# Second attention of a fused transformer block: two unread matmuls of ones ahead of each pair of column scores

## The chip, the cores and the metric

The kernel runs on one core of one Trainium2 chip. The metric is device time in microseconds (us), here that of the one core. The engines are named as the profile names them: PE is TensorE's matmuls, PEld its weight loads, DVE is VectorE, ACT is ScalarE, POOL is GpSimd, SP is SyncE, which issues most DMAs. The granted clock of TensorE has two levels, 1.2 GHz (0.50 in the rows) and 2.4 GHz (1.00); a number between them is a mean over a stretch.

## What is computed

A latent attention block is followed by a small transformer block with its own causal attention and a mixture of experts. The part that matters here is the second attention: 4 batches of 16 heads (64 in all), 1024 positions, head size 16.

```python
scores = jnp.einsum('bhqd,bhkd->bhqk', q, k) / jnp.sqrt(jnp.float32(hd))
causal = jnp.tril(jnp.ones((s, s), bool))
scores = jnp.where(causal, scores, jnp.finfo(scores.dtype).min)
attn = jax.nn.softmax(scores, axis=-1)
o = jnp.einsum('bhqk,bhkd->bhqd', attn, v)
```

The first attention has the same form with a head size of 32.

## The kernel before

The stages follow one another: composed weights, latent projections, attention `a1`, a stage between (projection, norm, new q, k and v), attention `a2`, a stage after, routing, experts, combination. `attention` (L1517) is one function for both.

**Tiling.** The 64 heads go in 16 groups of 4 (`GROUP`, `GROUPS`). q and k stand in SBUF with the head's dimension on the partitions, split into a high and a low part, as float32r. `depth` is three times the head size, since three products of high and low parts are summed in one matmul: 96 rows in `a1`, 48 in `a2`. `together` is 1 in `a1` and 2 in `a2`: there two heads share a tile of 128 partitions, the even one from partition 0, the odd one from partition 64, so matmuls of an even and an odd head use different row halves of the PE array.

**Two passes over the scores.** `row_scores` makes scores with queries on the partitions, in 24 pieces of two heads a group (tile `a_r`, four PSUM banks), and VectorE reduces them to the row maxima. `column_scores(g, s)` (L1747) makes them once more with keys on the partitions (tile `a_st`, three PSUM banks, bank `s % 3`); two further rows (`depth + 2`, so 98 and 50) subtract the maximum. ScalarE turns each into exponentials (`a_p`, L1716), POOL cuts the diagonal ones (L1627), and `value_products` (L1760) multiplies them with v (`a_o`, fp32, all 128 rows, four heads side by side in 32 columns each).

**Order.** A group has 12 units of four steps, one for each head: `s = 4 * u + h`. Column widths of the units (`column_width`) are 512, 384, 256, 128, then 512 five times, 384, 256, 128; their sum is 4608. In the hand-made order, TensorE issues step s, then the row scores of the next groups that `PIECES_AFTER[s]` lists, and after the last step of unit u the value products of unit u - 2. In units 0 and 1 these are the last two units of the group before, 256 and 128 columns wide. `turn_output` and `turn_maxima` are transposes on TensorE. TensorE's instructions run in this order, so a waiting one holds up all behind it.

**Waits.** ScalarE adds one to `p_ready` with each exponential. A column score of step N (counted through all groups) waits until the exponential of step N - 3 has ended, since that one read the same bank:

```python
if STEPS * g + s >= 3:
    pe.wait_ge(p_ready, STEPS * g + s - 2)
```

Of the kernel before, what the change touches and what calls it, by code (L numbers as in the profile page):

```python
# [9 lines left out]
BF16 = mybir.dt.bfloat16  # L10
# [6 lines left out]
P = 128  # L17
B, T, C = 4, 1024, 256
H, HD, L = 16, 16, 32
# [174 lines left out]
def renew_semaphores(nc, sems):  # L194


    nc.clear_and_free_semaphores(sems)
    sems.clear()
    nc.all_engine_barrier()
# [1231 lines left out]
STEPS = GROUP * UNITS  # L1431
# [15 lines left out]
def column_width(u):  # L1447
    qc, j, q0 = COLUMNS[u]
    return 512 * (qc + 1) - q0
# [64 lines left out]
    return piece, maxima, output  # L1514


def attention(nc, t, name, cst, mask, qk, vs, part_rows, scale, os, xs=None):  # L1517


    FILLS = 8  # L1520
    if xs is not None:
        zeros = t.sbuf(f"{name}_zeros", [P, TILES * C // FILLS])
        blank, filled = t.sem(f"{name}_blank"), t.sem(f"{name}_filled")
    together = P // (4 * part_rows)
# [3 lines left out]
    ps_st = [t.psum(f"{name}_st{n}", [P, 512]) for n in range(3)]  # L1528
# [19 lines left out]
    r_ready, r_free, st_ready, p_ready, masked, pv_done = (  # L1548
        t.sem(f"{name}_" + n) for n in ("r_ready", "r_free", "st_ready", "p_ready", "masked", "pv_done"))
# [8 lines left out]
    def part_of(w, g, h, first, rows):  # L1558
        n, base = place_of(g, h)
        return stack[w][n][base + first:base + first + rows]  # L1560
# [11 lines left out]
    with nc.Block() as block:  # L1572
# [149 lines left out]
        def _(pe):  # L1722
# [24 lines left out]
            def column_scores(g, s):  # L1747
                u, h = divmod(s, GROUP)
                qc, j, q0 = COLUMNS[u]
                width = column_width(u)  # L1750
                if g == 0 and s == 0:
                    pe.wait_ge(ones_in, 16 * SETS * GROUP)
                if s == 0:
                    pe.wait_ge(mrow_in[g % SETS], 16 * 2 * GROUP * (g // SETS + 1))
                if STEPS * g + s >= 3:
                    pe.wait_ge(p_ready, STEPS * g + s - 2)
                nc.tensor.matmul(ps_st[s % 3][:, 0:width], part_of(1, g, h, 0, depth + 2)[:, j * P:(j + 1) * P],  # L1757
                                 part_of(0, g, h, 0, depth + 2)[:, q0:q0 + width], start=True, stop=True).then_inc(st_ready, 1)
# [39 lines left out]
            for g in range(GROUPS):  # L1798
                for s in range(STEPS):
                    if s in TURN_AT and g >= TURN_AT[s]:  # L1800
                        turn_output(g - TURN_AT[s], TURN_AT[s])
                    column_scores(g, s)
                    for n in PIECES_AFTER[s]:
                        G, k = piece_ahead(g, n)
                        if G < GROUPS:
                            row_scores(G, k)
                        if n == MAXIMA_AFTER and g + 1 < GROUPS:
                            turn_maxima(g + 1)
                    u, h = divmod(s, GROUP)
                    if h == GROUP - 1:  # L1810
                        if u >= 2:
                            value_products(g, u - 2)
                        elif g > 0:
                            value_products(g - 1, UNITS - 2 + u)
# [5 lines left out]
def build(nc, a, outs):  # L1820
    internal = lambda name, shape, dt=F32: nc.dram_tensor(name, shape, dt, kind="Internal").ap()
    qk = [[internal(f"{w}_{hl}", [NH, 2 * HD, T]) for hl in ("high", "low")] for w in "qk"]
    vs = internal("v_rows", [NH, P, KB * 2 * HD])
    os = internal("attended", [NH // 4 * 2, P, 4, 4 * HD])
    x1, n1, h = (internal(n, [B, T, C]) for n in ("x1", "n1", "h_rows"))
    xs, ys = (internal(n, [TILES * P, C]) for n in ("sorted_rows", "expert_rows"))
    sems = []
    with ExitStack() as whole:
        t = outer = Tools(nc, whole, sems)
        cst = {"block": t.sbuf("constants", [P, WIDTH["block"]])}  # L1830
        mask = t.sbuf("mask", [P, 512])
        wout = t.sbuf("w_out1", [P, 2, C])
        cout = t.sbuf("bias_out1", [P, C])
        masked = t.sem("masked")
        with nc.Block() as block:
            @block.gpsimd
            def _(pool):
                nc.gpsimd.memset(mask[:, :], 0.0).then_inc(masked, 1)
                pool.wait_ge(masked, 1)

                nc.gpsimd.affine_select(out=mask[:, 384:512], in_=mask[:, 384:512], compare_op=ALU.is_ge, fill=MASKED, base=0,
                                        pattern=[[-1, P]], channel_multiplier=1)
        with ExitStack() as ctx:
            t = Tools(nc, ctx, sems)
            cst["latent"] = t.sbuf("latent_constants", [P, WIDTH["latent"]])
            rope = t.sbuf("rope", [P, 2, T])
            wlat = t.sbuf("w_latent", [P, CC, 2, 2, 2, P])
            blat = t.sbuf("b_latent", [P, 2, 2, 2])
            with ExitStack() as inner:
                compose_weights(nc, Tools(nc, inner, sems), {which: a[which] for which in PACKS}, cst, a["rope"], rope, wlat, blat, wout, cout)  # L1850
            with ExitStack() as inner:
                latent_projections(nc, Tools(nc, inner, sems), a["x"], cst, rope, wlat, blat, qk, vs)
        with ExitStack() as ctx:
            attention(nc, Tools(nc, ctx, sems), "a1", cst, mask, qk, vs, 2 * HD, float(L) ** -0.5, os)
        renew_semaphores(nc, sems)
        with ExitStack() as ctx:
            between_attentions(nc, Tools(nc, ctx, sems), a["x"], os, cst, wout, cout, x1, n1, qk, vs)
        with ExitStack() as ctx:
            attention(nc, Tools(nc, ctx, sems), "a2", cst, mask, qk, vs, HD, float(HD) ** -0.5, os, xs)
        renew_semaphores(nc, sems)  # L1860
        logits = outer.sbuf("logits", [P, TT, E])
        weight = outer.sbuf("weight", [P, TT, 2])
        place = outer.sbuf("place", [P, 2, TT], U32)
        tile_expert = outer.sbuf("tile_expert", [P, TILES // 2, 4], mybir.dt.int32)
        with ExitStack() as ctx:
            after_attentions(nc, Tools(nc, ctx, sems), n1, os, cst, h, logits)
        with ExitStack() as ctx:
            route(nc, Tools(nc, ctx, sems), cst, logits, weight, place, tile_expert)
        with ExitStack() as ctx:
            e = Tools(nc, ctx, sems)  # L1870
            w1s = [e.sbuf("w1_high", [P, E, CC, F], FP16), e.sbuf("w1_low", [P, E, CC, F], BF16)]
            w2s = [e.sbuf("w2_high", [P, E, F // P, C], FP16), e.sbuf("w2_low", [P, E, F // P, C], BF16)]
            bb = [e.sbuf("bb1", [P, E, F // P]), e.sbuf("bb2", [P, E, C])]
            with ExitStack() as inner:
                scatter_and_split(nc, Tools(nc, inner, sems), h, place, xs, a["w1"], a["w2"], w1s, w2s, [a["bb1"], a["bb2"]], bb)
            with ExitStack() as inner:
                experts(nc, Tools(nc, inner, sems), cst, xs, ys, tile_expert, bb, w1s, w2s)
        with ExitStack() as ctx:
            combine(nc, Tools(nc, ctx, sems), cst, weight, place, ys, h, x1, outs["out"])
# [23 lines left out]
```

## Time and profile before

| | us |
|---|---|
| three runs | 2742.04, 2734.96, 2726.13 |
| median | 2734.96 |
| profiled execution | 2727.19 |
| its span, first to last instruction | 2725.5 |

The span is that of the profiled execution and stands 1.7 us below its time. The page cuts it into 40 slices of 68 us each: the first attention lies in slices 6 to 13, the second in slices 18 to 28, the experts in slices 31 to 38. Where a window over a stretch is given, its busy times are in us with the number of instructions in brackets, and the granted clock is the mean over the stretch. Matmuls are pipelined and their ends are modelled, so a busy share near 1 does not say that the array does useful work all the time.

### The profile page before, as it was taken

The numbers are of one execution on the slowest core, as the hardware profiler recorded it, in microseconds if no ns is written. First come the engines' busy times: TensorE is split into PE (matmuls) and PEld (weight loads), VectorE is DVE, ScalarE is ACT, GpSimd is POOL, SyncE is SP. The second block draws the span as 40 slices with busy tenths as digits, with TensorE's granted clock in tenths as the row PEclk, the third lists the DMA queues.
The fourth block names the chain that finished last, engine by engine and source line by source line (L and its number), as shares of the span: only waits on it lengthen the run. The fifth ranks groups of instructions, "written<-read, shape, count | busy, mean of one in ns | idle before, by whom it ended". The sixth has DMA issues, their size and how long they took to land. (4 is left out here: it accounts for less than half of the span.)

```text
span 2725.5 us, 44399 instructions
## 1 busy us (share of the span) xinstructions
PE 2106.4 (77%) x13288; PEld 1265.2 (46%) x13289; DVE 1583.9 (58%) x4585; ACT 1048.0 (38%) x2498; POOL 335.1 (12%) x425
## 2 busy tenths in 40 slices
PE   5888399999998655539999999997601999999900
PEld 3444155555554444314444444434501778787800
DVE  3888387888873333357666666633633444444469
ACT  0111046666666111106555555552122333333300
POOL 0000101111111000011111111110075000000072
PEclk8999679999999877758666666667755999999955
DMA  3666845555550466553343232303276111111172
GB/s 115 177 186 182 183 107 129 130 125 120 118 118 13 125 158 162 153 94 95 85 104 87 74 69 52 58 10 102 85 249 208 39 38 38 38 38 38 33 233 79
DMA packets 337239, 289.41 MB, mean 106 GB/s; under 512 B 192160, under 2 KB 286368, under 8 KB 335568
## 3 DMA queue, kind: packets, MB, share of 16 engines
q1 hardware_dynamic: 327120, 256.63, 36.9%
q0 software_dynamic: 8064, 26.42, 2.8%
q10 hardware_dynamic: 1920, 4.72, 0.9%
q8 instruction: 65, 1.06, 0.2%
q14 instruction: 70, 0.57, 0.1%
HBM read 166.88 MB, written 119.54 MB: 105 GB/s over the span
## 5 line engine op out<-in xcount | busy, mean ns | idle before, releaser
L1716 ACT ACTIVATE a_p<-a_st 128x512 f32<-128x512 f32 (+3 forms) x1536 | 675.4, 493 | 520.0 <-PE a_st L1757 506.6
L1757 PE MATMUL a_st<-a_q,a_k 98*128 98x512 f32 (+7 forms) x1536 | 584.0, 447 | 22.1 <-ACT a_p L1716 8.8
L1733 PE MATMUL a_r<-a_k,a_q 48*128 48x512 f32 (+7 forms) x1536 | 482.8, 448 | 132.8 <-DMA a_k<-k_high 92.3
L1645 DVE CUSTOM_DVE_ANT_0 a_kept<-a_r,mask 128x128 f32<-128x128 f32 (+3 forms) x1024 | 455.9, 486 | 186.3 <-PE a_r L1733 181.5
L1757 PEld LDWEIGHTS a_st<-a_q,a_k 98*128 98x128 f32 (+1 forms) x1536 | 310.6, 223 | 318.1 <-ACT a_p L1716 186.6
L1774 PE MATMUL a_o<-a_p,a_v 128*32 128x512 f32 (+3 forms) x3072 | 396.7, 596 | 0.0
L1648 DVE TENSOR_REDUCE a_mx<-a_r 128x1 f32<-128x512 f32 x512 | 329.4, 685 | 104.3 <-PE a_r L1733 102.2
L1733 PEld LDWEIGHTS a_r<-a_k,a_q 96*128 96x128 f32 (+1 forms) x1536 | 282.0, 229 | 222.2 <-DMA a_k<-k_high 93.1
L1627 POOL TENSOR_SCALAR_AFFINE_SELECT a_p<-a_p 128x512 f32<-128x512 f32 x256 | 163.0, 637 | 1067.0 <-ACT a_p L1716 1067.0
L1159 PE MATMUL ex_h<-ex_xh,w_high 128*128 128x128 f16 x1152 | 247.4, 226 | 0.1
L1159 PE MATMUL ex_h<-ex_xl,w_high 128*128 128x128 bf16 x1152 | 240.4, 220 | 0.0
L1159 PE MATMUL ex_h<-ex_xh,w_low 128*128 128x128 f16 x1152 | 240.1, 220 | 0.0
L1218 ACT ACTIVATE ex_gelu<-ex_h,bb 128x128 f32<-128x128 f32 x576 | 164.7, 368 | 157.7 <-PE ex_h L1159 157.5
L1252 DVE CAST ex_ah<-ex_gelu 128x512 f16<-128x512 f32 x144 | 61.5, 427 | 209.8 <-ACT ex_gelu L1218 209.6
L1173 PE MATMUL ex_y<-w_high,ex_ah 128*128 x576 | 157.1, 273 | 0.2
L1173 PE MATMUL ex_y<-w_low,ex_ah 128*128 x576 | 157.0, 272 | 0.0
L1173 PE MATMUL ex_y<-w_high,ex_al 128*128 x576 | 156.9, 272 | 0.0
L1159 PEld LDWEIGHTS ex_h<-ex_xh,w_high 128*128 x1152 | 111.6, 97 | 53.2 <-issue 2.0
L1146 PE MATMUL ex_x<-constants,ex_xc 128*128 128x128 f32 x144 | 30.1, 292 | 134.0 <-DMA ex_xc<-sorted_rows 129.0
L1323 POOL DMA_INDIRECT co_y<-expert_rows,place x64 | 65.1, 1017 | 523.7 <-PEq L1314 504.5
L483 PE MATMUL lp_pair<-lp_xT,w_latent 128*128 128x512 f32 x256 | 116.8, 605 | 0.7 <-ACT lp_xT L434 0.7
L1671 DVE RECIPROCAL a_recip<-a_r 128x16 f32<-128x16 f32 x64 | 16.5, 258 | 172.9 <-PE a_r L1789 172.9
(182 smaller groups left out, 2419.6 us busy)
## 6 DMA issues: line engine op xcount, KB each, us to landing
a_v<-v_rows SPq DMA_DIRECT2D x128, 128.0 KB, 4.6
sw<-w_dram SPq DMA_DIRECT2D x16, 1024.0 KB, 5.5
a_q<-q_high SPq DMA_DIRECT2D x120, 128.0 KB, 3.8
a_k<-k_high SPq DMA_DIRECT2D x120, 128.0 KB, 4.2
sorted_rows<-a_zeros POOLq DMA_DIRECT2D x8, 1152.0 KB, 5.5
ex_xc<-sorted_rows SPq DMA_DIRECT2D x72, 128.0 KB, 2.0
expert_rows<-ex_yc SPq DMA_DIRECT2D x72, 128.0 KB, 1.7
q_high<-lp_out SPq DMA_DIRECT2D x32, 256.0 KB
```

What stands on the lines that cost most here:

```text
L483: last = nc.tensor.matmul(ps_pair[r % 2][e][:, :], wlat[:, cc, w, e, g, :], xT[:, half, cc, :], start=(cc == 0), stop=(cc == CC - 1))
L1159: last = nc.tensor.matmul(ps_h[par][half][:, f, :], w1s[w][:, bass.ds(e, 1), cc, fc * P:(fc + 1) * P].rearrange("p a f -> p (a f)"), a[:, ...
L1173: last = nc.tensor.matmul(ps_y[par][:, :], a[:, par, fc, :], w2s[w][:, bass.ds(e, 1), fc, :].rearrange("p a n -> p (a n)"), start=(fc == 0 ...
L1218: nc.scalar.activation(act_f[:, par, fc, :], ps_h[par][half][:, f, :], ACT.Gelu_apprx_tanh, bias=bb1[:, bass.ds(e, 1), fc:fc + 1].rearrang ...
L1323: nc.gpsimd.indirect_dma_start(y[:, ck * NT + j, e, :], None, ys, bass.IndirectOffsetOnAxis(place[:, e, ck * NT + j:ck * NT + j + 1], 0)). ...
L1627: nc.gpsimd.affine_select(out=corner, in_=corner, compare_op=ALU.is_ge, fill=0.0, base=0, pattern=[[0, GROUP], [1, P]], channel_multiplier ...
L1645: nc.vector.tensor_tensor_reduce(kept[:, n % BANKS, 0:width], scores, mask[:, 512 - width:512], 1.0, 3 * MASKED, ALU.add, ALU.max, best).t ...
L1648: nc.vector.tensor_reduce(best, scores, AX.X, ALU.max).then_inc(r_free, 1)
L1716: nc.scalar.activation(prob[:, h, u % KEPT, 0:width], ps_st[s % 3][:, 0:width], ACT.Exp, scale=scale).then_inc(p_ready, 1)
L1733: return nc.tensor.matmul(ps[e][:, 0:width], part_of(0, g, h, 0, depth)[:, qt * P:(qt + 1) * P], part_of(1, g, h, 0, depth)[:, k0 * P:k0 * ...
L1757: nc.tensor.matmul(ps_st[s % 3][:, 0:width], part_of(1, g, h, 0, depth + 2)[:, j * P:(j + 1) * P], part_of(0, g, h, 0, depth + 2)[:, q0:q0 ...
L1774: last = nc.tensor.matmul(ps_o[32 * h:32 * h + 32, 512 - width:512], vh[:, g % SETS, h, j, :], prob[:, h, u % KEPT, 0:width], start=(j == ...
```

## The change

A tile `flat` of 128x512 bf16 is filled with ones by a memset at the start of the program. In the second attention alone (`together == 2`), ahead of each even head's column score, TensorE issues two matmuls of ones with ones, as wide as the scores: the first on rows 0 to 63 into the bank of the even score, the second on rows 64 to 127 into the bank of the odd one. Nobody reads their results; the scores that follow overwrite them. To make both banks free, the wait moves: the pair waits for the exponential of step N - 2 (N is the even step), and the odd step has no wait of its own. In the first attention the wait is as before.

```diff
+                if together == 2 and h % 2 == 0:
+                    if STEPS * g + s >= 2:
+                        pe.wait_ge(p_ready, STEPS * g + s - 1)
+                    for e in range(2):
+                        rows = slice(64 * e, 64 * e + 64)
+                        nc.tensor.matmul(ps_st[(s + e) % 3][:, 0:width], flat[rows, 0:P], flat[rows, 0:width], start=True, stop=True)
-                if STEPS * g + s >= 3:
+                elif together == 1 and STEPS * g + s >= 3:
                     pe.wait_ge(p_ready, STEPS * g + s - 2)
...
+        flat = t.sbuf("flat", [P, 512], BF16)
...
+                nc.gpsimd.memset(flat[:, :], 1.0)
                 nc.gpsimd.memset(mask[:, :], 0.0).then_inc(masked, 1)
```

How TensorE's order changes is seen at two places. The first is the beginning of a group of the second attention, units 0 and 1, between the value products of 384 and of 128 columns; `a2_st0` to `a2_st2` are the three banks of column scores, `a2_r0` to `a2_r3` those of row scores, and q4 and q5 the tiles of the even and the odd pair of heads. Before:

```order
L1774 MATMUL a2_o<-a2_p,a2_v 32x384 x4
L1757 MATMUL a2_st0<-a2_q4,a2_k4 128x512
L1733 MATMUL a2_r3<-a2_k0,a2_q0 128x512
L1733 MATMUL a2_r0<-a2_k0,a2_q0 128x512
L1757 MATMUL a2_st1<-a2_q4,a2_k4 128x512
L1733 MATMUL a2_r1<-a2_k0,a2_q0 128x384
L1733 MATMUL a2_r2<-a2_k0,a2_q0 128x384
L1757 MATMUL a2_st2<-a2_q5,a2_k5 128x512
L1733 MATMUL a2_r3<-a2_k0,a2_q0 128x512
L1733 MATMUL a2_r0<-a2_k0,a2_q0 128x512
L1757 MATMUL a2_st0<-a2_q5,a2_k5 128x512
L1774 MATMUL a2_o<-a2_p,a2_v 32x256 x4
```

The same place of the changed kernel, from the first column score on:

```order
L1760 MATMUL a2_st0<-flat 128x512
L1760 MATMUL a2_st1<-flat 128x512
L1763 MATMUL a2_st0<-a2_q4,a2_k4 128x512
L1733 MATMUL a2_r3<-a2_k0,a2_q0 128x512
L1733 MATMUL a2_r0<-a2_k0,a2_q0 128x512
L1763 MATMUL a2_st1<-a2_q4,a2_k4 128x512
L1733 MATMUL a2_r1<-a2_k0,a2_q0 128x384
L1733 MATMUL a2_r2<-a2_k0,a2_q0 128x384
L1760 MATMUL a2_st2<-flat 128x512
L1760 MATMUL a2_st0<-flat 128x512
L1763 MATMUL a2_st2<-a2_q5,a2_k5 128x512
```

Nothing changes places: two rows are put in front of each even score, ahead of the row scores that follow it. The second place is the end of unit 1 on TensorE, where no row scores stand between the last steps. Before:

```order
L1757 MATMUL a2_st2<-a2_q4,a2_k4 128x384
L1757 MATMUL a2_st0<-a2_q5,a2_k5 128x384
L1757 MATMUL a2_st1<-a2_q5,a2_k5 128x384
L1774 MATMUL a2_o<-a2_p,a2_v 32x128 x4
L1757 MATMUL a2_st2<-a2_q4,a2_k4 128x256
```

And in the changed kernel:

```order
L1763 MATMUL a2_st2<-a2_q4,a2_k4 128x384
L1760 MATMUL a2_st0<-flat 128x384
L1760 MATMUL a2_st1<-flat 128x384
L1763 MATMUL a2_st0<-a2_q5,a2_k5 128x384
L1763 MATMUL a2_st1<-a2_q5,a2_k5 128x384
L1780 MATMUL a2_o<-a2_p,a2_v 32x128 x4
L1760 MATMUL a2_st2<-flat 128x256
L1760 MATMUL a2_st0<-flat 128x256
L1763 MATMUL a2_st2<-a2_q4,a2_k4 128x256
```

The scores of the second pair of heads now follow each other behind the ones, and a further pair of ones stands right behind the value product.

## Rows read from the trace of the kernel before

**Rows 1.** The page, busy tenths in 40 slices, and granted clock.

```profile
PE   5888399999998655539999999997601999999900
...
DVE  3888387888873333357666666633633444444469
ACT  0111046666666111106555555552122333333300
...
PEclk8999679999999877758666666667755999999955
```

**Rows 2.** Windows, first to last exponential: second attention, then first.

```profile
core 0: us, PE busy (x) PEld busy (x) DVE busy (x) ACT busy (x) POOL busy (x), PEclk, DMA share, GB/s
1221.08:1852.23 631.15, 594.43 (x3125) 264.50 (x3127) 383.70 (x1294) 350.62 (x799) 84.82 (x135) 0.67 0.31 69
367.86:877.07 509.21, 500.91 (x3130) 283.96 (x3133) 379.99 (x1294) 350.89 (x799) 80.89 (x127) 0.99 0.49 111
```

**Rows 3.** Windows, second attention: units 5 to 0 and 1 to 4, both levels.

```profile
1234.47:1257.39 22.92, 20.31 (x141) 8.66 (x137) 19.18 (x65) 15.17 (x34) 3.09 (x5) 1.00 0.15 53
1293.41:1302.15 8.74, 8.23 (x68) 3.94 (x64) 6.38 (x25) 5.99 (x18) 2.54 (x4) 1.00 0.63 174
1341.09:1374.82 33.73, 32.17 (x141) 14.06 (x137) 19.94 (x65) 15.87 (x33) 3.25 (x6) 0.50 0.16 54
1328.25:1341.09 12.84, 12.84 (x68) 6.28 (x65) 6.28 (x24) 6.54 (x17) 2.31 (x4) 0.50 0.97 157
1328.25:1374.82 46.57, 45.01 (x205) 20.34 (x201) 26.22 (x88) 22.41 (x50) 5.57 (x10) 0.50 0.38 82
```

**Rows 4.** Windows of value products (a_o) alone, around one fall and rise.

```profile
core 0: us, PE busy (x) PEld busy (x) ACT busy (x), PEclk, DMA share, GB/s
1397.35:1409.98 12.63, 5.05 (x40) 0.79 (x40) 0.00 (x0) 0.99 0.05 15
1409.98:1414.72 4.74, 0.71 (x13) 0.16 (x9) 0.00 (x0) 1.00 0.85 306
1414.72:1428.70 13.98, 5.75 (x40) 0.99 (x40) 0.59 (x1) 0.50 0.78 141
1428.70:1435.31 6.61, 2.00 (x12) 0.20 (x8) 0.59 (x1) 0.51 0.00 0
```

**Rows 5.** Timeline of PE at 1.00: start, length, instruction, count, idle time before.

```profile
1397.83 0.61 PE L1757 MATMUL a_st<-a_q,a_k 50*128 50x512 f32 x2
...
1400.31 0.40 PE L1757 MATMUL a_st<-a_q,a_k 50*128 50x512 f32 x1
...
1401.52 0.50 PE L1757 MATMUL a_st<-a_q,a_k 50*128 50x512 f32 x1
1402.05 0.50 PE L1733 MATMUL a_r<-a_k,a_q 48*128 48x512 f32 x2
1402.39 0.39 PE L1757 MATMUL a_st<-a_q,a_k 50*128 50x512 f32 x1
1402.71 1.07 PE L1774 MATMUL a_o<-a_p,a_v 128*32 128x512 f32 x8
...
1412.09 0.50 PE L1733 MATMUL a_r<-a_k,a_q 48*128 48x512 f32 x2 [0.97 <-DVE a_mx L1648]
```

**Rows 6.** Timeline of ACT, the same unit: four exponentials of 512 columns.

```profile
1398.02 2.06 ACT L1716 ACTIVATE a_p<-a_st 128x512 f32<-128x512 f32 x4 [2.87 <-PE a_st L1757]
```

**Rows 7.** Waits in 1234.47:1257.39: who for whom, total us, times, longest.

```profile
ACT a_p L1716 <- PE a_st L1757: 7.7, 12, 1.4
PEld a_st L1757 <- ACT a_p L1716: 4.8, 8, 0.8
PEld a_r L1733 <- DVE a_mx L1648: 3.4, 4, 1.4
DVE a_mx L1648 <- PE a_r L1733: 2.5, 4, 1.2
PE a_r L1733 <- DVE a_mx L1648: 2.0, 3, 1.0
```

**Rows 8.** Timeline at the start of the program.

```profile
0.83 0.53 POOL L1838 MEMSET mask<- 128x512 f32 x1 [0.29 <-POOLq L1897]
...
2.18 0.40 SPq L220 DMA_DIRECT2D latent_constants<-latent_dram  x1
```

More of the change, by code:

```diff
@@ L1514, in number_events, with attention @@
     return piece, maxima, output
-def attention(nc, t, name, cst, mask, qk, vs, part_rows, scale, os, xs=None):
+def attention(nc, t, name, cst, mask, flat, qk, vs, part_rows, scale, os, xs=None):
     FILLS = 8
@@ L1853, in build @@
         with ExitStack() as ctx:
-            attention(nc, Tools(nc, ctx, sems), "a1", cst, mask, qk, vs, 2 * HD, float(L) ** -0.5, os)
+            attention(nc, Tools(nc, ctx, sems), "a1", cst, mask, flat, qk, vs, 2 * HD, float(L) ** -0.5, os)
         renew_semaphores(nc, sems)
@@ L1858, in build @@
         with ExitStack() as ctx:
-            attention(nc, Tools(nc, ctx, sems), "a2", cst, mask, qk, vs, HD, float(HD) ** -0.5, os, xs)
+            attention(nc, Tools(nc, ctx, sems), "a2", cst, mask, flat, qk, vs, HD, float(HD) ** -0.5, os, xs)
         renew_semaphores(nc, sems)
```

## The prediction

> **What bounds the kernel now.** I read the slices of the page first [rows 1]: TensorE is at 9 tenths busy in both attentions, but its granted clock is at 9 tenths or more in slices 7 to 13 (first attention) and at 6 to 8 tenths in slices 19 to 27 (second). Then the two stages as windows [rows 2], each from its first to its last exponential: 509.21 us at a granted clock of 0.99 against 631.15 us at 0.67. They issue the same matmuls in the same order, some 3130 recorded each; the scores of the first read 98 and 96 rows of the array, those of the second 50 and 48. VectorE (384 us) and ScalarE (351 us) are far from full in the second. So TensorE's rate and the chains through it set this stage, and two thirds of it run at the lower of the two clock levels (1.2 GHz, 0.50 in the rows; 1.00 is 2.4 GHz).
>
> The price of the lower level is read from equal work at both levels [rows 3]. The units 5 to 11 of a group with unit 0 of the next take 22.92 us at 1.00 and 33.73 us at 0.50; units 1 to 4 take 8.74 and 12.84 us. A group of 12 units is therefore **31.66 us at 2.4 GHz and 46.57 us at 1.2 GHz** (the last row of the group is such a whole group). With 0.67 granted, 34% of the time was at the high level: 631.15 x (0.34/31.66 + 0.66/46.57) = 15.7 groups' worth, for 16 groups of which the last has less work. I use 15.7 below.
>
> What the engine did before the clock moved stands in [rows 4]: through a stretch with 40 records of value products (all 128 rows in use) it stayed at 1.00; through the next 4.74 us, with 13 records of narrow value products for 0.71 us and otherwise half-height scores, it was still 1.00 and then fell to 0.50; it came back after a stretch with wide value products and the transposes of the output. The thin stretch is where scores of 48 and 50 rows stand almost alone. I counted over the rows of all 16 groups that the falls inside the loop come at such thin places: around units 0 to 2, or in unit 6. That is the mechanism on which the change depends.
>
> **The change, part by part.** (1) *The ones.* Each group gets 24 pairs of matmuls, 2 x 4608 columns a side. What a column costs in a stream: two half-height 512-column matmuls on the same rows take 0.61 us where one takes 0.39 or 0.40 [rows 5], so 0.22 us for 512, 0.43 ns a column. Two on different rows together take 0.50 us, as long as one alone (the x2 row at 1402.05 against 1401.52 in [rows 5]). The pair of ones lies on different rows, so a pair costs one stream: 9216 x 0.43 ns = **4.0 us a group** at 1.00, 7.9 us at 0.50. No row has a 64-row bf16 matmul; bounds are 0 (it lies in an idle gap) and two streams, 8 us. I take one stream, since the fp32r rows of the same height are nearest.
>
> (2) *The moved wait.* The even score now waits for the exponential two before it, not three. Before, the third score of a unit could be issued ahead of the first exponential's end. Now, after that end, come the wake-up (0.05 us, from the timeline's starts), the ones (0.22), and the score alone (0.50), so ScalarE's third exponential starts some 0.8 us after the first ends, where the spacing in [rows 6] is 0.49 (four in 2.06 us). It then ends 1.4 us after the first. Queued behind the waiting TensorE instruction are the odd score, the row scores for VectorE and the value product. The value product itself starts about 0.7 us after the first exponential's end; it lasts 1.0 us at 512 columns, so the next unit's ones find their exponential done. With 256 or 128 columns it lasts 0.55 or 0.3 us and the exponential is late by 0.2 to 0.45 us. Four of 12 units are so (0, 1, 4, 5): **1.1 us a group**. The odd score loses its wait, which the even one now has.
>
> (3) *What hides it.* In the 22.92 us of [rows 7] TensorE waited 2.0 us for VectorE's reductions, and VectorE was busy 19.18 us [rows 3]; in unit 0 there is another 0.97 us [rows 5]. About **2.0 us a group** of the added streaming falls into such waits; the rest is on the path. At 1.00 a group is then 31.7 + 4.0 + 1.1 - 2.0 = **34.8 us**, at 0.50 it is 46.6 + 7.9 + 1.1 - 2.6 = 53 us.
>
> (4) *The clock.* Weighted with the share of the rows that they use, the ones are 9216 columns at half height, twice: as much as 9216 full columns, beside some 18400 of value products (4608 x 4 passes) and as many half-height equivalents of scores: a quarter more. They stand in every unit, so also in the thin ones: units 0 and 1 get 1024 and 768. The second attention's array work per time moves most of the way to the first's, which is at 0.99. I expect the clock to hold nearly always, with about 15% of the stage at 0.50: the stage enters at 0.50 as before, and a short fall in perhaps every other group. Then 15.7 / (0.85/34.8 + 0.15/53) = **576 us**, in place of 631: 55 us less.
>
> (5) *The rest.* One memset of 128x512 in front of the mask's; the mask's own took 0.53 us, ahead of the first load at 2.18 us [rows 8], so at most +0.5 us. The first attention takes its old branch: nothing. The row scores ahead of the second attention's first exponential have no ones: nothing. Its 768 added instructions (two matmuls for each of 384 pairs) stand on TensorE alone; no DMA and no queue of SP is moved, and POOL's masking and the stores only follow later or earlier with the exponentials.
>
> Sum against the profiled execution: 2727.2 (span 2725.5) - 55 + 0.5 = 2673. The median of the three runs, 2735, lies 8 us above it and they spread over 16 us. A stage that changes clock at different moments would do that; with a steadier clock I expect little of it to stay, and put the forecast at **2675 us**.
>
> **A rule against it.** The Trainium skill (TensorE: Matmul & The Clock Gate, "Why this matters for your kernels") ties mid-kernel drops of the clock to idle gaps of TensorE between bursts. By that rule the ones would not remove the falls, because TensorE is already at 594 of 631 us busy in the page's sense [rows 2]; that is rival C. The trace speaks against it in part: the fall in [rows 4] had no idle time of TensorE above 0.97 us in front of it [rows 5].
>
> **Rivals.** *A, cheaper:* the falls vanish and the ones lie mostly in waits. Group 33.7, 5% at 0.50: 15.7 / (0.95/33.7 + 0.05/53) = 539 us, total 2636. For it: first attention, 0.99. Against: in a stream of wide scores at 1.00 TensorE has few gaps to fill [rows 5].
>
> *B, slower: the pair does not overlap*, or a change from fp32r to bf16 and back costs as much as a second stream. Then each pair is 0.44 us at 512 columns: groups of 38.8 and 61 us, 15.7 / (0.85/38.8 + 0.15/61) = 644 us, total 2741. It decides from about 0.35 us for a wide pair; with 15% at 0.50 that is a group of 38 us and no gain. For it: no row shows such a pair. Against: row scores of 48 rows on different rows do overlap [rows 5]. The Trainium skill (TensorEngine Tiling, "Key Properties") says that a change of tiling mode drains the engine while different tiles run in parallel; the ones use the scores' own tiles, so by it there is no added drain.
>
> *C, much slower: the ones do not count for the clock.* Then it falls as before, 66% at 0.50: 15.7 / (0.34/34.8 + 0.66/53) = 707 us, total 2803.
>
> *D, half effect:* 40% at 0.50 gives 634 us, total 2730: no change. It is the point at which the gain in clock only pays for the work.
>
> **How the numbers follow.** Forecast, 2650 to 2710: 0.62. A: 0.08. Between forecast and D (2710 to 2721): 0.06. D and the good end of B, 2721 to 2749: 0.12. The bad end of B and C: 0.12. The range 2645 to 2738 leaves A's far end and the slow cases out. A measurement of this kernel can tell about 0.5% (14 us) from no change: faster 0.76, same 0.12, slower 0.12.
>
> **What would show it.** Windows over the second attention, first to last exponential: about 576 us at a clock near 0.92. A whole group at 1.00 of 34.8 us, and a wide pair of ones starting a few ns apart. Wrong if such a pair starts one stream apart (B), if the clock stays near 0.67 (C), or if the group at 1.00 is over 38 us. First attention and experts should keep their times.

## Result: 3.5% faster, below the forecast and its range

| | before | after |
|---|---|---|
| median of all runs | 2738.5 us (2726.1 to 2749.4, 4 runs) | 2640.7 us (2640.5 to 2650.8, 4 runs) |
| profiled execution (span) | 2727.2 us (2725.5) | 2650.8 us (2649.0) |
| granted clock over the span | 0.802 | 0.866 |

The ratio after to before is 0.9653, 95% interval 0.9605 to 0.9702. It is an estimate over the executions and not the quotient of the two medians. Executions over 1.5% above the fastest of their kernel count as slow and are left out of every ratio here, but not of medians and ranges (three of the 19 of the kernel before that stood beside the first experiments, and the 2715.5 us of the last experiment). The forecast was 2675 us and the range began at 2645, so the time lies 34 us under the one and 4 us under the other.

The slices of the page of the changed kernel, to be laid beside [rows 1]:

```profile
PE   5888289999999666626888888868304999999900
...
DVE  3888377777786243317777777726533444444469
ACT  0222026666666311102666666652123333333300
...
PEclk8999669999999686766999999998656999999955
```

Slices 19 to 27 hold the second attention. Their clock was 6 to 8 tenths and is now 9 in all but the first, while TensorE's busy share fell from 9 tenths to 8 in slices 20 to 26: the matmuls end sooner, although there are more of them. Next the program as windows, cut at the first and the last exponential of each attention. Kernel before:

```profile
core 0: us, PE busy (x) PEld busy (x) DVE busy (x) ACT busy (x) POOL busy (x), PEclk, DMA share, GB/s
0.00:367.86 367.86, 260.69 (x695) 137.43 (x697) 242.76 (x530) 51.35 (x92) 8.34 (x19) 0.85 0.58 161
877.07:1221.08 344.01, 182.35 (x609) 118.17 (x603) 136.24 (x412) 42.95 (x84) 9.76 (x15) 0.70 0.56 136
1852.23:2725.50 873.27, 568.00 (x5744) 461.15 (x5736) 441.20 (x1055) 252.18 (x726) 151.26 (x129) 0.81 0.30 95
```

Changed kernel, all five stretches, and last a whole group of the second attention at 1.00 with the two parts of another, units 5 to 0 and units 1 to 4:

```profile
0.00:372.78 372.78, 261.36 (x695) 137.87 (x697) 242.69 (x530) 51.32 (x92) 8.78 (x20) 0.84 0.58 159
372.78:886.21 513.43, 506.29 (x3130) 286.14 (x3133) 379.94 (x1294) 350.74 (x799) 80.54 (x127) 0.98 0.48 110
886.21:1233.11 346.90, 184.86 (x611) 120.11 (x605) 136.26 (x412) 42.90 (x83) 9.73 (x15) 0.68 0.56 135
1233.11:1776.21 543.10, 464.80 (x3895) 194.99 (x3897) 382.53 (x1294) 354.55 (x799) 84.48 (x135) 0.98 0.39 81
1776.21:2649.00 872.79, 567.98 (x5740) 460.89 (x5732) 441.00 (x1055) 251.49 (x726) 151.70 (x129) 0.81 0.30 95
1368.35:1402.10 33.75, 29.06 (x257) 12.41 (x253) 25.91 (x88) 22.23 (x50) 5.56 (x10) 1.00 0.51 107
1385.60:1409.55 23.95, 20.97 (x175) 8.73 (x173) 19.12 (x65) 15.87 (x34) 3.03 (x5) 1.00 0.29 80
1409.55:1419.35 9.80, 8.09 (x86) 3.67 (x84) 6.79 (x25) 6.36 (x18) 2.53 (x4) 1.00 1.06 168
```

**Where the time went.** The second attention went from 631.15 us at 0.67 [rows 2] to 543.10 us at 0.98: 88.05 us less. The other stretches moved by +4.9, +4.2, +2.9 and -0.5 us, +11.5 in all, which leaves the 76.5 us between the two spans. The first attention, whose code path is the same in both, fell to 0.50 in its last group in this execution; a later profile of the same changed kernel has 508.7 us there, as before. The stretch ahead of it takes 367.9 to 371.6 us in the later profiles, and the stretch between the attentions 344.5 to 348.5 us, in kernels that are alike there. So these stretches vary by some us from one execution to the next, and the 11.5 us need not be the change's: this execution lies 10 us over the median of its kernel, and the profiled execution of before lies 11 under its own.

**The group.** A whole group at 1.00 takes 33.75 us instead of 31.66. Half of the difference is in units 5 to 0 (22.92 to 23.95), half in units 1 to 4 (8.74 to 9.80; before in [rows 3]). TensorE's busy time in them went from 20.31 + 8.23 to 20.97 + 8.09 us, only 0.5 us more in sum, for 48 more matmuls.

The timeline of TensorE in the changed kernel shows why it is so little (columns as in [rows 5]):

```profile
1421.30 0.42 PE L1780 MATMUL a_o<-a_p,a_v 128*32 128x128 f32 x8
1421.93 0.39 PE L1760 MATMUL a_st<-flat 64*128 64x512 bf16 x2 [0.20 <-ACT a_p L1716]
1421.97 0.58 PE L1763 MATMUL a_st<-a_q,a_k 50*128 50x512 f32 x1
1422.08 0.70 PE L1733 MATMUL a_r<-a_k,a_q 48*128 48x512 f32 x2
1422.42 0.40 PE L1763 MATMUL a_st<-a_q,a_k 50*128 50x512 f32 x1
```

and so do its weight loads at the same place:

```profile
1421.93 0.10 PEld L1760 LDWEIGHTS a_st<-flat 64*128 64x128 bf16 x2 [0.47 <-ACT a_p L1716]
1421.93 0.20 PEld L1763 LDWEIGHTS a_st<-a_q,a_k 50*128 50x128 f32 x1
```

Both ones start at 1421.93 (x2, 0.39 us together; one alone has a median of 386 ns over the mixed widths), so they overlap. The score behind them ends at 1422.55, which is 0.62 us after the ones began. A score alone behind a wait took 0.50 us from its start [rows 5]. A wide pair costs the path 0.12 us, not the 0.22 us of a stream, since the score's own weight load of 0.20 us runs under the ones.

The waits in units 5 to 0 of the changed kernel, beside [rows 7]:

```profile
PEld a_st L1760 <- ACT a_p L1716: 8.2, 13, 0.9
ACT a_p L1716 <- PE a_st L1763: 8.0, 17, 1.5
...
PE a_st L1760 <- ACT a_p L1716: 1.9, 7, 0.4
PEld a_r L1733 <- DVE a_mx L1648: 1.8, 3, 0.7
...
PE a_r L1733 <- DVE a_mx L1648: 0.5, 2, 0.3
```

Of TensorE's 2.0 us of waiting for VectorE's reductions 0.5 us are left, and 1.9 us of waiting for the exponential, in front of the ones, stand beside them. Which of the two parts of the change did this is seen below, in the experiment with the moved wait alone.

**What is left at 0.50.** Group 0 up to unit 3, and in groups 1, 3, 8 and 12 a stretch inside unit 2 (in group 1 also in unit 3). Unit 2 of group 3 and of group 4 as windows:

```profile
1342.71:1347.45 4.74, 4.19 (x26) 1.81 (x28) 1.29 (x8) 2.00 (x6) 1.27 (x2) 0.64 1.05 127
1377.99:1381.17 3.18, 2.63 (x26) 1.30 (x28) 1.29 (x8) 1.98 (x6) 1.27 (x2) 1.00 1.07 133
```

The same 26 matmuls take 1.6 us more, and the clock is back within the unit. A clock of 0.977 over the stage (the window rounds it to 0.98) is 4.6% of it at 0.50, some 25 us: 11.8 us at the entry and four falls of 3.4 us.

### The profile page after: what moved, and what is told of

It is laid out like the page before. It is cut to its first block and busy times, and to the rows that moved or that the text cites. A ratio compares the mean times of both kernels' runs of the same rounds, so it can differ in the third digit from the quotient of the medians.

```text
span 2649.0 us, 45936 instructions
## 1 busy us (share of the span) xinstructions
PE 1985.3 (75%) x14056; PEld 1200.0 (45%) x14057; DVE 1582.4 (60%) x4585; ACT 1051.0 (40%) x2498; POOL 335.2 (13%) x426
## 5 line engine op out<-in xcount | busy, mean ns | idle before, releaser
L1716 ACT ACTIVATE a_p<-a_st 128x512 f32<-128x512 f32 (+3 forms) x1536 | 683.6, 493 | 435.1 <-PE a_st L1763 425.0
L1733 PE MATMUL a_r<-a_k,a_q 48*128 48x512 f32 (+7 forms) x1536 | 451.2, 405 | 121.8 <-DMA a_k<-k_high 96.4
L1763 PE MATMUL a_st<-a_q,a_k 98*128 98x512 f32 (+7 forms) x1536 | 518.2, 410 | 7.9 <-DMA a_q<-a_mrow 3.5
L1733 PEld LDWEIGHTS a_r<-a_k,a_q 96*128 96x128 f32 (+1 forms) x1536 | 261.2, 200 | 203.8 <-DMA a_k<-k_high 97.2
L1780 PE MATMUL a_o<-a_p,a_v 128*32 128x512 f32 (+3 forms) x3072 | 334.4, 508 | 0.0
L1763 PEld LDWEIGHTS a_st<-a_q,a_k 98*128 98x128 f32 (+1 forms) x1536 | 271.7, 195 | 125.4 <-ACT a_p L1716 93.2
L1760 PE MATMUL a_st<-flat 64*128 64x512 bf16 (+3 forms) x768 | 130.9, 336 | 66.7 <-ACT a_p L1716 60.8
L1760 PEld LDWEIGHTS a_st<-flat 64*128 64x128 bf16 x768 | 37.1, 93 | 227.8 <-ACT a_p L1716 199.3
```

The lines of the kernel that those rows point to most:

```text
L1716: nc.scalar.activation(prob[:, h, u % KEPT, 0:width], ps_st[s % 3][:, 0:width], ACT.Exp, scale=scale).then_inc(p_ready, 1)
L1733: return nc.tensor.matmul(ps[e][:, 0:width], part_of(0, g, h, 0, depth)[:, qt * P:(qt + 1) * P], part_of(1, g, h, 0, depth)[:, k0 * P:k0 * ...
L1760: nc.tensor.matmul(ps_st[(s + e) % 3][:, 0:width], flat[rows, 0:P], flat[rows, 0:width], start=True, stop=True)
L1780: last = nc.tensor.matmul(ps_o[32 * h:32 * h + 32, 512 - width:512], vh[:, g % SETS, h, j, :], prob[:, h, u % KEPT, 0:width], start=(j == ...
```

## The experiments

All edits are to the changed kernel. "Stage" is the second attention, from its first to its last exponential, in the profiled execution; "group" is a whole group at 1.00.

| kernel | median us (range, runs) | ratio to before, 95% | stage us | clock | group us |
|---|---|---|---|---|---|
| moved wait alone | 2707.6 (2695.0 to 2728.6, 10) | 0.9925 (0.9888 to 0.9961) | 603.5 | 0.76 | none whole |
| zeros for ones | 2643.4 (2638.3 to 2646.2, 4) | 0.971 (0.9648 to 0.9773) | 544.6 | 0.97 | 33.74 |
| one of the pair | 2676.8 (2670.0 to 2679.1, 4) | 0.9838 (0.9776 to 0.99) | 574.2 | 0.90 | 33.64 |
| one of 128 rows | 2727.4 (2721.1 to 2742.2, 10) | 0.9994 (0.9951 to 1.0038) | 623.5 | 0.92 | 37.27 |
| both on the same rows | 2719.8 (2704.8 to 2734.8, 10) | 0.9934 (0.9896 to 0.9971) | 609.7 | 0.94 | 36.77 |
| old wait, own bank | 2632.5 (2629.3 to 2637.9, 4) | 0.9633 (0.9574 to 0.9692) | 534.1 | 0.98 | 33.47 |
| half the columns | 2652.7 (2649.7 to 2667.7, 4) | 0.9722 (0.9658 to 0.9787) | 546.9 | 0.93 | 32.76 |
| pairs in six units | 2631.2 (2629.8 to 2633.9, 4) | 0.9624 (0.9566 to 0.9681) | 533.5 | 0.96 | 33.00 |
| changed kernel again | 2645.0 (2643.5 to 2652.4, 6) | 0.9646 (0.9618 to 0.9674) | 549.3 | 0.96 | 33.74 |
| old wait, six units | 2629.6 (2618.3 to 2645.4, 6) | 0.9592 (0.9554 to 0.963) | 533.1 | 0.94 | 32.50 |
| 34 rows | 2681.9 (2676.3 to 2703.8, 5) | 0.9778 (0.9742 to 0.9814) | 598.6 | 0.84 | 33.72 |
| old wait, odd scores only | 2676.5 (2674.4 to 2715.5, 4) | 0.9805 (0.9743 to 0.9867) | 574.6 | 0.86 | 32.77 |

The first four ran beside a median of 2738.3 us of the kernel before (19 runs), the next four beside 2739.3 (13 runs), the last four beside 2745.1 (11 runs).

**The moved wait alone.** Is it the ones that raise the clock?

```diff
-                    for e in range(2):
-                        rows = slice(64 * e, 64 * e + 64)
-                        nc.tensor.matmul(ps_st[(s + e) % 3][:, 0:width], flat[rows, 0:P], flat[rows, 0:width], start=True, stop=True)
```

> The moved wait alone, without the matmuls of ones. Theory (the ones pay by holding the clock, the wait itself costs a little): the second attention's granted clock is 0.60 to 0.70 as before the change, a whole group at 1.00 is 32 to 33 us, the stage (first to last exponential) 640 to 670 us, total 2740 to 2780 us. Rival (the gain is the wait's: the scores of a pair now stand side by side and overlap): stage 540 to 560 us, total 2640 to 2660 us.

The stage as a window:

```profile
1222.74:1826.26 603.52, 539.60 (x3125) 214.56 (x3127) 382.02 (x1294) 355.98 (x799) 84.47 (x135) 0.76 0.32 73
```

It came out 0.75% faster than before, with a clock of 0.76 against 0.67, where both the theory and the rival had missed it: a part of the rise needs no ones. No whole group ran at 1.00, but its units at 1.00, one by one, give the price of the wait: units 1, 4, 7 and 9 are 0.30, 0.23, 0.22 and 0.12 us longer than before, units 5 and 6 are 0.11 and 0.14 shorter, the others alike (unit 2 was never seen at 1.00). That is 0.6 us a group, where the prediction had 1.1 (an estimate: units 1 and 6 of the kernel before were each seen once at 1.00). In most groups the clock fell in unit 1 or 2 and was back in unit 3, where the kernel before came back around unit 6. That the scores of a pair of heads now stand closer together there is my reading of the cause; no run tests it. The remaining 60 us of the stage, from 603.5 to 543.1, and 2.7% of the time, come with the ones.

Units 5 to 0 at 1.00 with the moved wait alone, as a window, and two of TensorE's waits in it:

```profile
1309.68:1332.80 23.12, 20.05 (x141) 8.10 (x137) 19.02 (x65) 15.84 (x34) 3.03 (x5) 1.00 0.25 78
```

```profile
PE a_st L1760 <- ACT a_p L1716: 1.5, 5, 0.4
...
PE a_r L1733 <- DVE a_mx L1648: 1.1, 3, 0.4
```

Before, TensorE was idle for 22.92 - 20.31 = 2.6 us in this stretch; with the moved wait alone it is 3.1 us, with the ones 23.95 - 20.97 = 3.0 us. The waits for VectorE go from 2.0 to 1.1 us by the moved wait, and to 0.5 us with the ones. The ones thus add 0.83 us for 16 pairs (23.12 to 23.95) and leave the idle time as it was: hardly any of their cost is hidden in it.

**Zeros for ones.** Does the data matter?

```diff
-                nc.gpsimd.memset(flat[:, :], 1.0)
+                nc.gpsimd.memset(flat[:, :], 0.0)
```

> The same matmuls with zeros in place of ones. Theory (issued array work counts, not its data): clock 0.98, stage 543 us, total 2640 to 2650 us. Rival (switching data counts): the clock falls back to below 0.8, stage over 600 us, total over 2700 us.

```profile
1222.95:1767.50 544.55, 466.75 (x3895) 195.57 (x3897) 382.46 (x1294) 354.70 (x799) 84.47 (x135) 0.97 0.39 81
```

The stage and the clock are those of the ones, and so is a whole group:

```profile
1389.75:1423.49 33.74, 29.05 (x255) 12.38 (x253) 25.91 (x88) 22.23 (x50) 5.55 (x10) 1.00 0.53 107
```

Zeros serve as well as ones here. Both are constant; operands that vary were not tried.

**One of the pair.** The odd half is left out, so the time in the stream stays and half the rows stay empty.

```diff
-                    for e in range(2):
+                    for e in range(1):
```

> Only the first matmul of each pair (rows 0 to 63). The pair overlaps, so TensorE streams as long as with both: a group at 1.00 stays near 33.7 us. Theory (the share of the array's rows in use counts): more falls, clock 0.85 to 0.92, stage 565 to 590 us, total 2665 to 2695 us. Rival (only the time in which TensorE streams counts): clock 0.98, stage 543 us, total 2640 to 2650 us.

```profile
1223.65:1797.87 574.22, 497.02 (x3512) 209.84 (x3513) 383.26 (x1294) 354.48 (x799) 84.84 (x135) 0.90 0.34 76
1298.52:1332.16 33.64, 28.85 (x231) 12.56 (x228) 25.90 (x88) 22.23 (x50) 5.58 (x10) 1.00 0.44 108
```

The group is 0.1 us shorter only, so the second matmul of a pair costs 4 ns (0.1 us over 24 pairs), and it is worth 0.07 of clock and some 30 us of stage. TensorE streams as long in both kernels, and the clock differs: that rules out that only its busy time counts.

**One matmul of 128 rows for the two.** The same rows and columns, in one instruction and another tile size.

```diff
-                    for e in range(2):
-                        rows = slice(64 * e, 64 * e + 64)
-                        nc.tensor.matmul(ps_st[(s + e) % 3][:, 0:width], flat[rows, 0:P], flat[rows, 0:width], start=True, stop=True)
+                    nc.tensor.matmul(ps_st[s % 3][:, 0:width], flat[:, 0:P], flat[:, 0:width], start=True, stop=True)
```

> One matmul of ones over all 128 rows in place of the two of 64 rows: the same array work and stream time, but another tile size than the scores behind it. Theory A (a change of tile size costs little where TensorE has just waited): total 2640 to 2655 us. Theory B (each change drains the engine, about 0.1 us, twice for each of 384 pairs): a group at 1.00 of 36 us or more, stage 575 to 620 us, total 2675 to 2715 us.

Window of the stage and of a group, and the timeline of TensorE at a wide one:

```profile
1224.79:1848.32 623.53, 542.33 (x3465) 216.15 (x3514) 385.51 (x1294) 355.29 (x799) 84.82 (x135) 0.92 0.32 70
1381.75:1419.02 37.27, 32.28 (x222) 13.12 (x226) 26.08 (x88) 22.24 (x50) 5.58 (x10) 1.00 0.41 97
```

```profile
1400.60 0.39 PE L1758 MATMUL a_st<-flat 128*128 128x512 bf16 x1 [0.27 <-ACT a_p L1716]
1400.92 0.50 PE L1761 MATMUL a_st<-a_q,a_k 50*128 50x512 f32 x1
```

The score ends at 1401.42, 0.82 us after the ones began, where it was 0.62 with the pair. The score's weight load says where the difference begins:

```profile
1400.92 0.18 PEld L1761 LDWEIGHTS a_st<-a_q,a_k 50*128 50x128 f32 x1 [0.23 <-issue]
```

It starts 0.32 us after the ones, where with the pair it started along with them. The Trainium skill (TensorEngine Tiling (Array Packing), "Key Properties") has a change of tiling mode drain the engine; the trace agrees, with 0.32 us in place of 0.12 us ahead of a wide score. Over a group it is 3.5 us, 0.15 us for each of 24. The time is that of the kernel before: some 55 of the 80 us by which the stage is longer than with the pair are the dearer group (15.7 x 3.5 us), the rest goes with the lower clock, 0.92. It came out above both ranges (theory B ended at 2715 us).

**Both on the same rows and the same bank.** The pair without its overlap, as rival B has it.

```diff
-                        rows = slice(64 * e, 64 * e + 64)
-                        nc.tensor.matmul(ps_st[(s + e) % 3][:, 0:width], flat[rows, 0:P], flat[rows, 0:width], start=True, stop=True)
+                        rows = slice(0, 64)
+                        nc.tensor.matmul(ps_st[s % 3][:, 0:width], flat[rows, 0:P], flat[rows, 0:width], start=True, stop=True)
```

> Both matmuls of ones on rows 0 to 63 and into the even score's bank, so that they can't overlap: the same number and width, one stream more (0.22 us for a wide pair). Theory: a group at 1.00 grows from 33.7 to 36 to 37 us, the clock drops a little because the streams use half of the rows, stage 600 to 650 us, total 2695 to 2745 us. Rival (the second stream hides in waits, the overlap of the pair was worth nothing): total 2640 to 2660 us.

```profile
1226.67:1836.36 609.69, 535.19 (x3894) 255.06 (x3896) 385.15 (x1294) 354.45 (x799) 84.81 (x135) 0.94 0.35 72
1650.45:1687.22 36.77, 32.26 (x253) 15.69 (x251) 26.08 (x90) 22.20 (x50) 5.10 (x9) 1.00 0.36 65
```

```profile
1661.03 0.39 PE L1760 MATMUL a_st<-flat 64*128 64x512 bf16 x1
...
1661.25 0.38 PE L1760 MATMUL a_st<-flat 64*128 64x512 bf16 x1
```

The two now start 0.22 us apart: that is the stream of 512 columns. The group rises by 3.0 us and the ratio from 0.965 to 0.993. The overlap is thus worth most of the gain. The clock stays high, at 0.94, with the ones one behind the other. Rows and bank were changed together, so which of them prevents the overlap stays open.

**Old wait, each score's own bank.** Is the moved wait needed? Each score keeps the wait that it had, and one matmul of ones goes ahead of it, on the rows and the bank of that score.

```diff
-                if together == 2 and h % 2 == 0:
-                    if STEPS * g + s >= 2:
-                        pe.wait_ge(p_ready, STEPS * g + s - 1)
-                    for e in range(2):
-                        rows = slice(64 * e, 64 * e + 64)
-                        nc.tensor.matmul(ps_st[(s + e) % 3][:, 0:width], flat[rows, 0:P], flat[rows, 0:width], start=True, stop=True)
-                elif together == 1 and STEPS * g + s >= 3:
+                if STEPS * g + s >= 3:
...
+                if together == 2:
+                    rows = slice(64 * (h % 2), 64 * (h % 2) + 64)
+                    nc.tensor.matmul(ps_st[s % 3][:, 0:width], flat[rows, 0:P], flat[rows, 0:width], start=True, stop=True)
```

> The wait of the kernel before (each score waits for the exponential of three steps earlier) and one matmul of ones ahead of every score, on its own rows and into its own bank: the same array work, no moved wait. Theory A (the work holds the clock wherever it stands, and the moved wait costs about as much as the lost overlap of the ones): group at 1.00 33 to 34 us, clock 0.95 or more, total 2630 to 2650 us. Theory B (the moved wait, which alone gave 0.75%, is needed to keep the scores dense): clock under 0.92, total 2665 us or more.

```profile
1223.27:1757.34 534.07, 502.94 (x3896) 245.39 (x3897) 379.95 (x1294) 343.39 (x799) 84.82 (x135) 0.98 0.38 82
1307.35:1340.82 33.47, 31.59 (x255) 15.65 (x251) 25.76 (x89) 21.50 (x51) 5.58 (x9) 1.00 0.46 107
```

The moved wait is not needed. The clock is as high and the group 0.3 us shorter. Behind the entry the clock falls only once, in the last group, where the changed kernel has its four falls. TensorE's busy time in the group is 2.5 us more than with pairs (31.59 against 29.06); that ones which come singly cover less of each other would do this, but no run tests it. Yet the group is no longer: its idle time goes from 33.75 - 29.06 = 4.7 us to 1.9 us.

**Half the columns, and pairs in six units only.** How much of the ones is needed, and where?

```diff
-                        nc.tensor.matmul(ps_st[(s + e) % 3][:, 0:width], flat[rows, 0:P], flat[rows, 0:width], start=True, stop=True)
+                        nc.tensor.matmul(ps_st[(s + e) % 3][:, 0:width // 2], flat[rows, 0:P], flat[rows, 0:width // 2], start=True, stop=True)
```

> The pair of ones at half the score's width. Theory: half the cost and half the array work: a group at 1.00 of 32.6 to 33.0 us, clock 0.89 to 0.95, the two nearly cancel, total 2635 to 2660 us. Rival (a quarter of the added array work is enough as well): clock 0.98, total 2620 to 2630 us. Rival (half is too little): clock near the 0.76 or so that the wait alone gives, total 2690 us or more.

```diff
-                    for e in range(2):
+                    for e in range(2 if u in (11, 0, 1, 2, 5, 6) else 0):
```

> The pair of ones only in units 11, 0, 1, 2, 5 and 6, around the places where the clock fell before. Theory (only the thin places need them): a group at 1.00 of 32.9 us, clock 0.92 to 0.97, stage 530 to 550 us, total 2630 to 2650 us. Rival (the falls move to the other units): clock under 0.88, total 2670 us or more.

Stage and group with half the columns:

```profile
1225.75:1772.65 546.90, 470.18 (x3895) 194.40 (x3897) 379.82 (x1294) 354.99 (x799) 84.82 (x135) 0.93 0.38 80
1530.11:1562.87 32.76, 28.03 (x256) 11.76 (x253) 25.68 (x91) 22.25 (x50) 5.10 (x8) 1.00 0.42 74
```

and with pairs only in six units of twelve:

```profile
1225.11:1758.63 533.52, 456.94 (x3511) 186.56 (x3513) 380.55 (x1294) 354.81 (x799) 84.82 (x135) 0.96 0.36 82
1665.57:1698.57 33.00, 28.38 (x228) 11.76 (x228) 25.78 (x88) 22.25 (x51) 5.10 (x8) 1.00 0.27 51
```

Both make the group 0.7 to 1.0 us cheaper. Thinning everywhere loses it again through the clock (0.93, with 12 falls in place of 4); leaving the ones out where wide value products stand anyway keeps 0.96 and 33.00 us, and comes to 533.5 us.

**The two combined, two halves, and the changed kernel again.**

> The changed kernel once more, beside the others on the same chip: 2640 to 2645 us. Its first profiled execution had a fall of the clock in the last group of the first attention, which I take for chance: a profile without it has a first attention of 507 to 510 us and a second of 540 to 546 us. If the fall belongs to the change, the first attention is at 513 us again.

```profile
1225.85:1775.13 549.28, 471.96 (x3895) 197.27 (x3897) 382.55 (x1294) 354.69 (x799) 84.47 (x135) 0.96 0.38 80
```

The first attention is back at 508.7 us, as expected; the stage, at 549.3 us and 0.96, is above the 540 to 546. The first profile had 543.1 at 0.98, and the same four short falls; the second has one more, in the last group, of 20 us. Two executions of one kernel differ by 6 us here, which is the grain of these comparisons.

The version that joins the old wait with the six units has the code of the old-wait experiment, with this condition:

```diff
-                if together == 2:
+                if together == 2 and u in (11, 0, 1, 2, 5, 6):
```

> The old wait, one matmul of ones ahead of each score on its own rows and bank, but only in units 11, 0, 1, 2, 5 and 6. Theory (both savings add): a group at 1.00 of 32.4 to 32.9 us, clock 0.94 to 0.98, stage 522 to 536 us, total 2618 to 2634 us. Rival (without the moved wait and the ones elsewhere the clock falls in other units): total over 2645 us.

```profile
1223.69:1756.77 533.08, 497.75 (x3512) 229.21 (x3513) 379.77 (x1294) 343.33 (x799) 84.64 (x135) 0.94 0.35 82
1588.06:1620.56 32.50, 30.29 (x229) 14.06 (x225) 25.72 (x89) 21.44 (x51) 5.09 (x8) 1.00 0.39 75
```

It has the shortest group, 32.50 us, and the lowest median, 15 us (0.6%) under that of the changed kernel beside it (2629.6 against 2645.0). Six runs each, whose ranges touch (2618.3 to 2645.4 and 2643.5 to 2652.4): likely better, not much more than the measurement can tell. Its clock of 0.94 must not be read as more falls. It stands at 0.50 for the first 58 us of the stage (to 1282.2), where the changed kernel had 11.8 us; after that one fall is left, in the last group, and groups 2 to 13 take 32.5 us each. Whether the late entry belongs to this kernel or to this execution stays open. A mean over a stage mixes the entry with what the loop does.

Pairs on 34 rows each have the same two tiles, columns and duration (median 386 ns), and fewer rows with operands:

```diff
-                        rows = slice(64 * e, 64 * e + 64)
+                        rows = slice(64 * e, 64 * e + 34)
```

> The pairs of ones on 34 rows each in place of 64, so still on the same tiles and as long. Theory A (the rows that really carry operands count): 53% of the added work, clock 0.88 to 0.93 as with one of a pair, stage 560 to 585 us, total 2660 to 2690 us. Theory B (the occupied tile of 64 rows counts): clock 0.97, total 2640 to 2650 us.

```profile
1226.48:1825.09 598.61, 527.11 (x3891) 217.26 (x3893) 384.01 (x1294) 355.49 (x799) 84.60 (x135) 0.84 0.35 73
1423.11:1456.83 33.72, 29.04 (x251) 12.39 (x252) 25.90 (x90) 22.24 (x51) 5.56 (x9) 1.00 0.49 96
```

The group is the same to 0.03 us and the clock 0.84 instead of 0.96 to 0.98. The profiled execution was this kernel's slowest, 22 us over its median, so 0.84 is rather low, under what theory A gave, and so is the stage too long for it. The median, 2681.9 against 2645.0 beside it, lies in theory A's range, and the granted clock over the whole program was 0.852 to 0.855 in the other four executions, as in those with one of the pair (0.853 to 0.855).

And the old wait with ones ahead of the odd scores alone (`together == 2 and h % 2 == 1` for the condition):

> The old wait, ones only ahead of each odd score, on its own rows (64 to 127) and bank, in all units: half of the added array work. Theory (half the work holds the clock half as well, as one of a pair did): a group at 1.00 of 32.6 to 33.0 us, clock 0.88 to 0.95, stage 540 to 565 us, total 2640 to 2670 us. Rival (the clock falls only in the thin places and those are helped enough): total 2620 to 2635 us.

```profile
1224.35:1798.95 574.60, 531.67 (x3513) 241.41 (x3515) 380.67 (x1294) 349.24 (x799) 84.61 (x135) 0.86 0.33 76
1501.62:1534.39 32.77, 29.97 (x229) 13.89 (x225) 25.67 (x89) 21.68 (x51) 5.56 (x9) 1.00 0.40 103
```

574.6 us at 0.86: stage, clock and median all missed what I expected. Half as many ones give about half of the gain in time, as with one of the pair (574.2 us at 0.90). The stage is as long, but by another way: the group is cheaper without the moved wait (32.77 against 33.64 us) and the clock lower.

## Why the prediction came out wrong in size and right in kind

**The bound: right. The mechanism: right, but not the whole of it.** Two thirds of the stage ran at the lower clock level, and the ones raised it. The moved wait alone gives 603.5 us, the ones bring it to 543.1. Three ways of halving them (one of the pair, odd scores only, 34 rows) gave clocks of 0.84 to 0.90, between the 0.67 and 0.76 without ones (old and moved wait) and the 0.96 to 0.98 with all of them. That the wait alone lifts the clock from 0.67 to 0.76, with no added work, the prediction had not, and its cause is not shown.

**The ones overlap: right; a whole stream for each pair: too much.** They start together, and the same-rows experiment shows what B would have been: 3.0 us a group and 2720 us, where B gave 2741. But the path pays 0.12 us for a wide pair, not 0.22, since the weights of the score behind load under the ones. Sum check: +2.1 us a group measured, less 0.6 for the wait, is some 1.5 us for 24 pairs, 0.06 us each; the prediction had 4.0 - 2.0 = 2.0 us. The 0.22 us itself is right, though its row was misread: the two scores of [rows 5] at 1397.83 are the second and third of their unit, so heads on different row halves, and the later one more likely stands behind a row score on its own half. The same-rows experiment shows it cleanly, with two matmuls on the same rows 0.22 us apart.

**The moved wait: right in kind, too high.** 0.6 us a group for the predicted 1.1. Units 1, 4 and 5 were among those named; 1 and 4 paid, 0 and 5 did not, and 7 and 9 did. That it would change the clock by itself I had not considered.

**What hides it: wrong.** The waits for VectorE do shrink from 2.0 to 0.5 us, but 0.9 us of that is the moved wait's doing, and TensorE's idle time is the same with the ones as without them (3.0 and 3.1 us). That fits ones that are cheap because the weight load runs under them, and not because they fall into waits. So 4.0 us was too much cost and 2.0 us too much cover, and the two errors partly cancelled. The 0.97 us named beside the 2.0 us is one of the three waits in it.

**The group**, from the last three: 33.74 us for 34.8. **The share at 0.50: the larger miss.** I took 15%, "a short fall in perhaps every other group". There were falls in 4 of the 15 groups behind the first, each of about 3.4 us at 0.50 (72% of the 4.74 us of the unit shown), and group 0 was back by unit 4: 4.6%. Each term by itself, in the prediction's formula: with 4.6% and groups of 34.8 and 53 us, 15.7 / (0.954/34.8 + 0.046/53) = 555 us, 21 less than 576; with 15% and 33.74 us, 560 us, 16 less. Both give 539; measured was 543.1. The step that failed is the one on the clock, the 15% of the stage at 0.50 where 4.6% were measured, with the size of the group second. Both errors had one sign, and the range did not reach to the case where both hold, which was rival A: group 33.7, 5% at 0.50, 539 us. Its numbers were met nearly to the digit, though the ones do not lie in waits as it says; it had a chance of 0.08 because I held the 15% for likely, on no row of its own. The first attention, at 0.99 [rows 2], was the only row that showed this code with more rows of the array in use, and it spoke for A.

**The sum.** The 34 us between forecast and median: the stage is 33 us shorter than forecast, the other stages were 11 us longer in the profiled execution, and the median lies 10 us under that execution, where I had put it 2 above. The last two cancel, and have nothing to do with the change: the medians of before and after differ by 98 us, the profiled executions by 76.

**The other rivals.** C is refuted: the clock is 0.98, not 0.67. D is refuted as well, since 4.6% of the stage is at 0.50 and not 40%; no change did come out for the variant with one matmul of 128 rows, by a dearer group (37.27 us) at a clock of 0.92. TensorE's longest idle gap in the stage of the kernel before is 0.97 us, and the clock fell all the same. TensorE was 94% busy at 0.67 (594 of 631 us), and is 86% busy at 0.98 (465 of 543 us). A part of that is the lower level, at which a matmul lasts longer; but with both at 1.00 a group still goes from 90% busy (28.5 of 31.66 us) to 86% (29.1 of 33.75 us). In this stage the clock rose while the idle share did too. The rule of the Trainium skill (TensorE: Matmul & The Clock Gate, "Why this matters for your kernels"), which ties drops in the middle of a kernel to idle gaps, does not agree with these runs.

**The rest: right.** The memset takes 0.52 us, at the start of the program, and the last stretch kept its time to 0.5 us.

## What to carry to other kernels

Where the granted clock is low in a stage in which TensorE is busy, look at how many of the array's rows its matmuls read. Matmuls that nobody reads can pay for themselves there, if they use the tile size of those around them, lie on different rows so that they overlap, and stand in front of a matmul whose weights are still loading; one matmul of full height and the same width in place of each pair gave nothing here. Put them where the thin work is first (six of twelve units did here), and price both levels of the clock before choosing their number.

## What the runs showed of the hardware that I had not expected

- Zeros serve as well as ones: clock 0.97, group 33.74 us, as with ones (constant data in both).
- With equal columns, tiles and durations, the rows that carry operands made the difference: 64 rows a side 0.96 to 0.98, 34 rows 0.84 in the stage; over the whole program, in all executions, 0.866 to 0.872 against 0.842 to 0.855.
- The second of two overlapping 64-row matmuls cost 4 ns (33.74 against 33.64 us for 24 of them). A 128-row matmul between 64-row ones cost 0.15 us more than the pair, on the mean of all widths.
- Changing between fp32r and bf16 on tiles of one size shows no price that these rows could tell: the ones and the score behind them together took 0.12 us more than the score alone, less than one stream of 0.22 us.
- Moving one wait, with no work added, raised the clock from 0.67 to 0.76, and made each group at 1.00 some 0.6 us longer and the kernel 0.75% faster.
